# Granule numbers from matrix products, one-hots built a chunk ahead, and 8-bit lanes in the second layer's expansion

### What is the reference?

```python
h = jnp.maximum(_layernorm(x, axis=-1), 0.0)
# second layer (_L1_gnn_ref)
h = features * (deg_out ** (-0.5))[:, None] @ weight
rst = jax.ops.segment_sum(h[src], dst, num_segments=n_nodes)
rst = rst * (deg_in ** (-0.5))[:, None] + bias
...
# third layer (_L2_gnn_ref)
msg = jax.nn.relu(x[src] + edge_attr)
agg = jax.ops.segment_sum(msg, dst, num_segments=x.shape[0])
h = x + agg
h = jax.nn.relu(h @ W1 + b1)
return h @ W2 + b2
```

### What was edited?

1. The six broadcasts of target rows per chunk and the DVE comparisons over them (`find`) are gone. In their place DVE makes for each column a 99x128 bf16 matrix of "partition number reached the block's end" (`reach`), PE multiplies it with three columns of bf16 parts of the block's steps, into PSUM columns 384 to 392 of the odd banks, and DVE adds the three parts of three columns at a time into `found` (`take`). The ends and steps of all 660 columns are made once, in `plan_targets`: a DMA broadcasts the block numbers, DVE makes a one-hot of them, four float32 products select the steps and ends, and DVE splits and shifts them.
2. DVE makes the one-hots of chunk c+1 (`turn`) before it does the rest of chunk c, in both layers' expansions. Before, it made those of chunk c there.
3. In the second layer the lanes are stored and broadcast as 8-bit integers, so that a broadcast is 256 KB and not 512 KB; `split_parts` makes both forms. The third layer still reads the bf16 form.

The diff, cut to its core:

```diff
@@ -160,14 +161,17 @@
...
     at += 5 * SB * P // 2
+    m.lane_bytes = m.lane_rows.rearrange("p c t -> p (c t)").bitcast(I8).rearrange("p (c t) -> p c t", c=10)[:, 0:5, :]
+    m.lane_bytes_out = arena[:, ARENA - TSX // 4:ARENA].bitcast(I8)
+    assert ARENA - TSX // 4 >= BOTH + EXT + 2 * NODE
     m.turned16 = arena[:, at:at + SB * P].bitcast(BF16).rearrange("p (c t) -> p c t", c=2)
...
     at += 10 * SB * D
-    m.target_rows = arena[:, at:at + 12 * 2 * SPARE].rearrange("p (g f) -> p g f", g=12)
-    at += 12 * 2 * SPARE
+    m.reached = arena[:, at:at + 12 * P // 2].bitcast(BF16).rearrange("p (c e f) -> p c e f", c=2, e=6)
+    at += 12 * P // 2
     assert at <= ARENA
@@ -220,6 +224,9 @@
...
     assert free + AIMED <= 4 * TP
+    m.group_ends = m.granule_no
+    m.group_steps = tables[:, at - TD // 2:at - TD // 2 + AIMED * 3 // 2].bitcast(BF16).rearrange("p (k n) -> p k n", n=3)
+    assert AIMED * 3 <= TD
     m.onehot_attr = [part.bitcast(BF16).rearrange("p (f s) -> p f s", s=CB) for part in (attr_onehot, tables[:, free:free + CB * P // 2])]
@@ -277,7 +284,7 @@
...
     m.lanes_dram = dram("lanes_dram", (TSX * P,), BF16)
-    m.targets = dram("targets", (BUCKETS, 2 * SPARE))
+    m.lanes8_dram = dram("lanes8_dram", (TSX * P,), I8)
     m.target_rows_dram = dram("target_rows_dram", (3, KD * P), I32)
@@ -1281,6 +1292,20 @@
...
+            dve.wait_ge(s["known"], 16)
+            link(v.tensor_copy(rest, known.bitcast(I32)))
+            v.tensor_scalar(picks, rest, m.lane_no[0:BUCKETS, :], None, ALU.is_equal).then_inc(s["picked"], 1)
+            dve.wait_ge(s["chosen"], 4)
+            dve.wait_ge(s["numbers"], 2)
+            for n in range(2):
+                cols = slice(n * half, (n + 1) * half)
+                link(v.tensor_tensor(m.group_ends[0:BUCKETS, cols], m.psum[n][0:BUCKETS, 0:half], base[0:BUCKETS, cols], ALU.subtract))
+                link(v.tensor_copy(steps_of(0)[:, cols], m.psum[2 + n][0:BUCKETS, 0:half]))
+                link(v.tensor_tensor(rest[:, cols], m.psum[2 + n][0:BUCKETS, 0:half], steps_of(0)[:, cols], ALU.subtract))
+                link(v.tensor_copy(steps_of(1)[:, cols], rest[:, cols]))
+                link(v.tensor_tensor(steps_of(2)[:, cols], rest[:, cols], steps_of(1)[:, cols], ALU.subtract))
         @block.tensor
@@ -1294,26 +1319,30 @@
...
             nc.tensor.matmul(m.psum[6][:, 0:BUCKETS], m.ones[0:NB, :], upto[:, 0:BUCKETS], start=True, stop=True).then_inc(s["turned"], 1)
+            pe.wait_ge(s["picked"], 1)
+            for n in range(4):
+                nc.tensor.matmul(m.psum[n][0:BUCKETS, 0:half], table[:, n // 2 * SPARE:n // 2 * SPARE + BUCKETS],
+                                 picks[:, n % 2 * half:(n % 2 + 1) * half], start=True, stop=True).then_inc(s["chosen"], 1)
...
                            allow_small_or_imprecise_dtypes=True).then_inc(s["numbers"], 1)
-            nc.gpsimd.iota(m.granule_no, pattern=[[P, AIMED]], base=0, channel_multiplier=1,
-                           allow_small_or_imprecise_dtypes=True)
+            nc.gpsimd.iota(base, pattern=[[P, AIMED]], base=0, channel_multiplier=0,
+                           allow_small_or_imprecise_dtypes=True).then_inc(s["numbers"], 1)
...
         def _(sp):
-            sp.wait_ge(s["stored"], 1)
-            sp.dma_start(m.targets, table).then_inc(s["back"], 16)
             sp.wait_ge(s["stored"], 2)
...
                              allow_slow_non_contiguous=True).then_inc(s["back"], 16)
-            sp.wait_ge(s["back"], 64)
+            sp.wait_ge(s["back"], 48)
+            sp.dma_start(known.bitcast(I32), m.target_rows_dram[0, 0:AIMED].partition_broadcast(BUCKETS)).then_inc(s["known"], 16)
             for r, to in enumerate((m.target_block, m.target_bank, m.target_row)):
                 sp.dma_start(to, m.target_rows_dram[r, :].rearrange("(a k) -> a k", a=1)).then_inc(s["back"], 16)
-            sp.wait_ge(s["back"], 112)
+            sp.wait_ge(s["back"], 96)
@@ -1355,6 +1385,7 @@
...
                     a.activation(lane_rows[:, n:n + size], m.psum[n // QUAD][:, 0:size], ACT.Copy).then_inc(s["lanes_out"], 1)
+                    a.activation(lane_bytes[:, n:n + size], m.psum[n // QUAD][:, 0:size], ACT.Copy).then_inc(s["lanes_out"], 1)
@@ -1367,10 +1398,12 @@
...
             def _(sp):
-                sp.wait_ge(s["lanes_out"], -(-TSX // QUAD))
+                sp.wait_ge(s["lanes_out"], 2 * -(-TSX // QUAD))
                 sp.dma_start(m.lanes_dram.rearrange("(k t p) -> t k p", t=P, p=P), lane_rows.rearrange("t (k p) -> t k p", p=P)
                              ).then_inc(s["stored"], 16)
-                sp.wait_ge(s["stored"], 16)
+                sp.dma_start(m.lanes8_dram.rearrange("(k t p) -> t k p", t=P, p=P), lane_bytes.rearrange("t (k p) -> t k p", p=P)
+                             ).then_inc(s["stored"], 16)
+                sp.wait_ge(s["stored"], 32)
@@ -1410,17 +1443,12 @@
...
             def lanes(n, c):
-                sp.dma_start(m.lane_rows[:, c % 5, :], m.lanes_dram[bass.ds(n * (SB * P), SB * P)].partition_broadcast(P)
+                to, rows = (m.lane_bytes, m.lanes8_dram) if layer == 2 else (m.lane_rows, m.lanes_dram)
+                sp.dma_start(to[:, c % 5, :], rows[bass.ds(n * (SB * P), SB * P)].partition_broadcast(P)
                              ).then_inc(lanes_in[c % 5], 16)
...
                 sp.dma_start(m.attr_rows[:, c % 5, :, :], records[:, bass.ds(n * SB, SB), REC_ATTR:REC]).then_inc(attr_in[c % 5], 16)
-            def rows(n, c):
-                numbers = bounded_values(nc, ENG.SP, m.target_block[:, bass.ds(n * SET, SET)], NB)
-                for e in range(SET):
-                    sp.dma_start(m.target_rows[:, c % 2 * SET + e, :], m.targets[bass.ds(numbers[e], 1), :].rearrange("a f -> (a f)")
-                                 .partition_broadcast(P)).then_inc(rows_in[c % 2], 16)
@@ -1433,20 +1461,16 @@
...
-            def step(n, c, more, next_rows):
+            def step(n, c, more):
                 if more:
...
                     lanes(n + 5, c)
+                if more == "all":
                     if layer == 3:
...
                         attr(n + 5, c)
-                if next_rows:
-                    if layer == 2:
-                        sp.wait_ge(s["found"], n * SET + SET + 1)
-                        settle(sp)
-                        rows(n + 2, c)
                 store(n, c)
@@ -1454,14 +1478,11 @@
...
                     attr(c, c)
-            if layer == 2:
-                for c in range(2):
-                    rows(c, c)
             with sp.Fori(0, BODIES - 1) as i:
                 for c in range(chunks):
-                    step(i * chunks + c, c, True, True)
+                    step(i * chunks + c, c, "all")
             for c in range(chunks):
-                step((BODIES - 1) * chunks + c, c, c < chunks - 5, c < chunks - 2)
+                step((BODIES - 1) * chunks + c, c, "all" if c < chunks - 5 else "lanes" if c == chunks - 5 else "")
             for c in range(5):
@@ -1482,24 +1503,30 @@
                 dve.wait_ge(s["expanded"], n * 4 + 4)
-                v.tensor_scalar(m.turned16[:, c % 2, :], m.lane_rows[:, c % 5, :], m.lane_no[:, :], None, ALU.is_equal
+                rows = m.lane_bytes if layer == 2 else m.lane_rows
+                v.tensor_scalar(m.turned16[:, c % 2, :], rows[:, c % 5, :], m.lane_no[:, :], None, ALU.is_equal
                                 ).then_inc(s["turned"], 1)
-            def find(i, c):
+            def reach(i, c):
                 n = i * chunks + c
-                dve.wait_ge(rows_in[c % 2], i * (chunks // 2 * 16 * SET) + c // 2 * (16 * SET) + 16 * SET)
+                dve.wait_ge(s["expanded"], n * 4 + 4)
                 for e in range(SET):
-                    row = m.target_rows[:, c % 2 * SET + e, :]
-                    dve.wait_ge(s["found"], n * SET + e + 1)
-                    v.scalar_tensor_tensor(m.junk[:, e % 2, 0:BUCKETS], row[:, 0:BUCKETS], m.granule_no[:, bass.ds(n * SET + e, 1)],
-                                           row[:, SPARE:SPARE + BUCKETS], ALU.is_le, ALU.mult,
-                                           accum_out=m.found[:, bass.ds(n * SET + e, 1)]).then_inc(s["found"], 1)
+                    v.tensor_scalar(m.reached[0:BUCKETS, c % 2, e, :], m.iota_row[0:BUCKETS, :], m.group_ends[0:BUCKETS, bass.ds(n * SET + e, 1)],
+                                    None, ALU.is_ge).then_inc(s["reached"], 1)
+            def take(i, c, u):
+                n = i * chunks + c
+                v.tensor_reduce(m.found[:, bass.ds(n * SET + u // 2 * (SET // 2), SET // 2)],
+                                quad[:, 2 * u + 1, FOUND:FOUND + 3 * (SET // 2)].rearrange("p (e n) -> p e n", n=3), AX, ALU.add
+                                ).then_inc(s["taken"], 1)
...
                 v.tensor_copy(to, quad[:, 2 * u:2 * u + 2, 0:2 * PARTS].rearrange("p k (t f) -> p k t f", f=PARTS)).then_inc(s["put_dve"], 1)
+                take(i, c, u)
```

(45 more changed lines are left out.)

### What does the profiler show before the change?

The page is one execution under the profiler, slowest core; times in us unless marked ns, Lnnn a source line. Parts: engine busy times, 40 slices in busy tenths (PEclk is TensorE's granted clock), DMA queues, the critical chain, the costliest instruction groups (busy, mean ns, idle before and its releaser), DMA issues. The chain is left out here.

```text
span 10575.5 us, 186075 instructions
## 1 busy us (share of the span) xinstructions
PE 6175.4 (58%) x34202; PEld 4869.3 (46%) x34203; DVE 6111.9 (58%) x21186; ACT 2042.6 (19%) x6369; POOL 5057.4 (48%) x4974
## 2 busy tenths in 40 slices
PE   2677777777666222211466523336665788888886
PEld 2566566566544111111355411125554566666664
DVE  8666666666598333222688766665554444444444
ACT  4222222222212111111111021110001122222222
POOL 0566666666563000000477400018883677777773
PEclk8555555555556555555788755557777555555556
DMA  7544444444364789888788777765455333333333
GB/s 135 140 131 129 129 131 127 130 132 128 110 129 100 120 138 136 133 131 120 186 234 230 154 177 184 182 153 145 142 139 98 92 82 82 80 81 81 80 82 38
DMA packets 1915478, 1361.99 MB, mean 129 GB/s; under 512 B 1273046, under 2 KB 1736665, under 8 KB 1913312
## 3 DMA queue, kind: packets, MB, share of 16 engines
q1 hardware_dynamic: 1672848, 906.60, 40.0%
q0 software_dynamic: 200704, 415.20, 15.3%
q10 hardware_dynamic: 40912, 29.67, 1.3%
HBM read 989.13 MB, written 361.86 MB: 128 GB/s over the span
## 5 line engine op out<-in xcount | busy, mean ns | idle before, releaser
L1845 POOL DMA_INDIRECT arena<-expanded,idx x1152 | 1404.1, 1219 | 1566.8 <-DVE idx L1701 1071.4
L1078 POOL DMA_INDIRECT sorted_edges<-arena,idx x1664 | 1619.1, 973 | 1088.1 <-issue 609.0
L1970 POOL DMA_INDIRECT arena<-node_table,idx x1760 | 1660.9, 944 | 557.0 <-issue 392.2
L1560 PE MATMUL banks<-arena 128*128 x3520 | 657.7, 361 | 1982.0 <-issue 1868.2
L1006 PE MATMUL banks<-arena,onehot 128*128 x3520 | 1174.7, 441 | 653.1 <-DVE onehot L944 616.2
L1560 PEld LDWEIGHTS banks<-arena 128*128 128x128 bf16 x3520 | 366.4, 104 | 2273.2 <-issue 2189.2
L1006 PEld LDWEIGHTS banks<-arena,onehot 128*128 128x128 f32 x3520 | 896.3, 316 | 917.4 <-issue 908.0
L1946 PE MATMUL banks<-arena 128*128 128x64 f32 x3520 | 1214.1, 448 | 0.0
L1941 PE MATMUL banks<-arena 128*64 128x65 f32 x3520 | 843.2, 343 | 401.7 <-ACT arena L1957 401.2
L1946 PEld LDWEIGHTS banks<-arena 128*128 128x128 f32 x3520 | 883.5, 311 | 210.5
L1787 PE MATMUL banks<-arena 128*128 128x193 bf16 (+1 forms) x4608 | 621.0, 305 | 486.9 <-DVE arena L1753 347.7
(11 more groups left out here) (397 smaller groups left out, 11572.6 us busy)
## 6 DMA issues: line engine op xcount, KB each, us to landing
arena<-sorted_edges SPq DMA_DIRECT2D x220, 524.0 KB
arena<-lanes_dram SPq DMA_DIRECT2D x220, 512.0 KB, 13.8
expanded<-arena SPq DMA_DIRECT2D x110, 784.0 KB, 13.5
arena<-in_attr_rows SPq DMA_DIRECT2D x576, 130.0 KB
arena<-targets SPq DMA_DIRECT2D x660, 100.0 KB
arena<-sorted_edges SPq DMA_DIRECT2D x110, 536.0 KB, 4.3
arena<-row_keys SPq DMA_DIRECT2D x110, 512.0 KB, 4.9
arena<-sorted_edges SPq DMA_DIRECT2D x110, 512.0 KB, 4.1
```

Of the source, the lines that this page charges most:

```text
L1078: nc.gpsimd.indirect_dma_start(m.sorted, bass.IndirectOffsetOnAxis(ap=m.idx[:, j % (4 * CH):j % (4 * CH) + 1], axis=0), m.out_ring[:, slot ...
L1560: done = nc.tensor.matmul(quad[:, 2 * u + j // 2, j % 2 * PARTS:(j % 2 + 1) * PARTS], m.turned16[:, c % 2, (4 * u + j) * P:(4 * u + j + 1) ...
L1845: nc.gpsimd.indirect_dma_start(to, None, rows, bass.IndirectOffsetOnAxis(ap=m.idx[:, c % aims * groups + g:c % aims * groups + g + 1], axis=0)
L1970: nc.gpsimd.indirect_dma_start(slots[:, j % SLOTS, 0:D], None, m.table, bass.IndirectOffsetOnAxis(ap=m.idx[:, j % SLOTS:j % SLOTS + 1], ax ...
```

### How long did it take before?

| | before |
|---|---|
| profiled execution's own time, us | 10,577.35 |
| its span, us | 10,575.5 |
| mean granted PE clock | 0.576 |
| PE busy, us (share) | 6175.4 (58%) |
| PEld busy, us (share) | 4869.3 (46%) |
| DVE busy, us (share) | 6111.9 (58%) |
| ACT busy, us (share) | 2042.6 (19%) |
| POOL busy, us (share) | 5057.4 (48%) |
| DMA over the span | 1361.99 MB, mean 129 GB/s |
| queue q1, share of 16 engines | 40.0% |
| lanes broadcast (L1413) | 220 DMAs of 512 KB |
| targets broadcast (L1422) | 660 DMAs of 100 KB |
| expanded rows of the second layer stored (L1433) | 110 DMAs of 784 KB |

### What was predicted before the run?

It took broadcast transfers to bound the second layer's expansion and PE's idle wait for one-hots to slow the third's: 10578 - 700 (second) - 115 (third) + 15 (overhead) = 9778 us, predicted as 9780 us, range 9610 to 9960 us.

### What happened to the run time?

Change in run time: -10.1%.

The changed kernel took 9515.11 us (median of 8 runs, 9501.09 to 9520.67), the kernel before 10585.96 us in the same series: a ratio of 0.8988, 95% interval 0.8978 to 0.8998. The profiled execution took 9512.55 us, its span is 9510.2 us.

What follows compares the result with a forecast made beforehand.

Steps and rivals of the forecast that it cites:

- the first 20 chunks of an expansion: Start of both expansions: slower than the rest, about 220 us in the third layer, the same expected in the second.
- the third layer's chunk at 7.3 us: Third layer's expansion: one-hots a chunk ahead bring 8.6 us a chunk to 7.3 us, 115 us less over 90 chunks.
- PE's 3.36 us for a pair of groups: Both expansions: PE, free of DVE's turn, repeats a pair of groups each 3.36 us, so 6.7 us a chunk.
- a DMA share of 1.0: Third layer's expansion: the DMA share of 0.79 was taken to make 6.8 us of transfers in each chunk.
- The second layer's chunk: Second layer's expansion: estimated to fall from 14.9 to 7.8 us a chunk, the stage from about 1620 to about 920 us.
- a floor of 6.5 us: Second layer's expansion: 1040 KB of 1896 KB left per chunk, at the tail's 160 GB/s, give at least 6.5 us.
- The way in which the kernel could have become slower: Second layer: PE stalls 1.85 us at each of six added products, 17.8 us a chunk, kernel about 10,800 us; slower: 0.02.
- The overhead: Longer target plan, second copy and store of the lanes and a dependent tail: together about 15 us more.
- 256 KB less: Second layer's expansion: halving the 512 KB of lanes was counted in the 1040 KB left per chunk.

### Why was the prediction right in direction and too small?

**Main cause of the outcome.** The kernel got 1071 us faster (10,585.96 to 9515.11 us) mainly because the six small broadcasts of target rows in each chunk of the second layer's expansion are no longer issued. Put back into the changed kernel, with nothing reading them and only SP waiting for them, long after they land, they lengthened that stage from 790.6 to 1566.7 us (before: 1624.0) and the kernel to 10,265.88 us. The other cause is the one-hots made a chunk ahead. In the third layer they gave 260.5 us; alone in the old kernel they also gave the full gain there (10,316.64 us, stage 677.3 us for 947.5). In the second layer they gave 204 us, only once the broadcasts were gone (994.5 us without them, 790.6 with them; 3 us with the broadcasts still there), and these 204 us are contained in the 776 us between 790.6 and 1566.7. In order: with the one-hots still in their own chunk, the stage fell by 629.5 us (1624.0 to 994.5), and by 204 us more with the one-hots ahead, 833.4 us together.

**What failed, in short.** The prediction forecast 800 us less and 1071 us came. Two steps failed. It took the first 20 chunks of an expansion to be slow, at 220 us, which cost 90 us of forecast gain; they run at the pace of all others. And it held the third layer's chunk at 7.3 us by two limits that did not bind, PE's 3.36 us for a pair of groups (6.7 us a chunk) and a DMA share of 1.0 (6.8 us); the chunk measured 6.2 us, 116 us in all. The second layer's chunk was mis-sized besides, 7.8 us for 7.2, 67 us.

**The bound of the second layer's old stage: right in name, wrong in kind.** The prediction blamed the broadcasts, and took what they cost to be their share of the bytes (1040 KB of 1896 KB are left, at 160 GB/s a floor of 6.5 us). The time was mostly in their number: put back unread as one DMA of 600 KB they cost 1.1 us a chunk (kernel 9608.71 us), as six of 100 KB 6.6 us, and as six of 12.5 KB 4.5 us (kernel 10,012.12 us). In the one chunk read from each trace, half of the difference between six and one was SP's issue time (2.65 us) and half the longer issue of SP's next broadcast (2.64 us). That the floor of 6.5 us came near the measured 7.1 us is luck: with 256 KB more in each chunk, 8.1 us by that floor, the stage ran at 196 GB/s and 6.8 us.

**Mis-sized: 7.8 us a chunk in the second layer.** It measured 7.1 to 7.2 us (790.6 us / 110), which is 67 us of the error. The added products were cheap, 0.48 us for three, and PE's sequence lost no more than 0.54 us to wait for DVE ahead of them. The way in which the kernel could have become slower, 1.85 us of idle time for each of six products, did not occur: such a gap stands once behind three products, not behind each.

**The step that failed: 20 slow chunks at the start of an expansion.** The prediction read 220 us for the third layer's first 20 chunks from a window of 6080 to 6300 us. That window held 50 us of the stage before, as the windows view of the kernel before shows when it is split at the first DMA of the expansion (the same columns: length, busy time of PE, PEld, DVE, ACT and POOL with instructions, clock, DMA share, GB/s):

```profile
6080.00:6130.00 50.00, 0.00 (x0) 0.00 (x0) 40.83 (x19) 17.28 (x8) 0.00 (x0) 0.50 0.15 64
6130.00:6300.00 170.00, 60.82 (x317) 32.96 (x317) 108.16 (x254) 32.51 (x78) 0.00 (x0) 0.50 0.89 208
```

PE does nothing in the first 50 us; 317 products in the other 170 are 20 chunks at 8.6 us, the pace of all others. The second layer's start was not slow either: 110 chunks at its pace of 7.1 us are 780 of its 790.6 us. The misread window put 220 us instead of 20 x 7.8 = 156 into the second layer, 64 us, and left 20 of the third layer's 110 chunks without a gain, 26 us.

**The step that failed in the third layer: 7.3 us a chunk.** It measured 6.2 us, 110 x 1.06 = 116 us. Two limits were taken for walls that are none. The 3.36 us between PE's pairs of groups, read as PE's own pace (6.7 us a chunk), are 2.2 us inside a chunk now (5705.06 to 5707.27) and 4.0 us from one chunk to the next, where PE waits for DVE; why PE repeated no faster before stays open. And a DMA share of 1.0 was taken as the ceiling: the share is 1.11 now, at 6.2 us, so 6.9 us of share in a chunk as before (0.79 x 8.6 = 6.8). The profile before had shown a share of 1.24 in the tail of the second layer, in the row from which the prediction took its 160 GB/s. What limits the chunk now is close to DVE, busy for 88%.

**The overhead: 15 us predicted, 29 measured.** The longer target plan starts the next stage 12.2 us later (SP's first load there at 2945.17 and not 2932.97 us), the stages from there to the expansion, in which the second form of the lanes is made and stored, take 4.8 us more, and 11.6 us are spread over the stages after.

**Together.** 67 + 64 us in the second layer, 116 + 26 us in the third, less 14 us of overhead make 259 us, nearly the 265 us between 9780 us and the result.

**The 8-bit lanes gave nothing.** The prediction counted 256 KB less as part of the gain. With bf16 lanes in their place the changed kernel took 9470.87 us (ratio 0.8962, against 0.8988), and the stage 760.4 us for 790.6: the bytes were no longer the limit, while the compare of 2,048 lanes takes DVE 1.28 us from 8-bit and 0.74 us from bf16, in the loop of PE and DVE that sets the chunk. The Trainium skill, in "VectorE: DVE Perf Modes", section "What auto-detection actually checks", lets the fastest mode work only where every tensor is 16-bit; these two durations agree with it.

**What stays open.** How the cost of a small broadcast divides between SP's issue and the transfer engines was read from one chunk's timeline, not isolated: with six broadcasts of 12.5 KB the DMA share was only 0.67, so SP's sequence alone may set that chunk, while with six of 100 KB it was 0.85. Issuing the same broadcasts from another engine's queue would part the two, and was not run. Whether DVE or PE's gap of 1.85 us sets the 7.1 us of the second layer was not tried by itself; with bf16 lanes DVE's compare was 0.54 us shorter and the chunk only 0.3 us, so PE's sequence stands close behind.

### What carries over to other kernels?

Price many small DMAs in a loop by their number, on the issuing engine and in its queue, before their bytes: here one wide broadcast in place of six gave 5.5 us a chunk, a product on an engine that was idle 80% of the time gave 6.6, and halving the bytes of a wide one gave nothing. A wait for a DMA names the transfer that lands late, which may be late for all that stands in the queue with it; put the transfers back with no reader to see what they cost. Before a pace is read from a window, cut the window at the stage's first instruction, and before a share is taken as a ceiling, look for a stretch where it is higher.

### What did the runs show of the hardware that was not expected?

The DMA share passes 1: 1.11 in the third layer's expansion at 254 GB/s, 1.14 in the second's at 196 and 206 GB/s, and 1.24 in the old tail, so the 0.88 of the second layer's old expansion was not the most that this measure reaches. The length of SP's DMA instruction is no constant: the issue of the same 256 KB broadcast took 1.0 to 1.9 us in the changed kernel between 3850 and 4050 us, and with the six 100 KB broadcasts back 5.0 to 8.0 us, but for one of 0.35 us.
